# One product for the shared expert's hidden rows, tanh in place of a sigmoid, and a mean shift moved from GpSimd to ScalarE and VectorE

## The diff under test

In routing the gate's sigmoid on ScalarE becomes silu, so that one VectorE product with the up half gives the hidden rows where two products were needed (up times sigmoid, times gate). There are now two up banks and one gate bank in PSUM, where there were two gate banks and one up bank. TensorE does all four shared products at the turn's start; ScalarE does the first silu ahead of the attention norm and the second behind it; VectorE does the products early in its list. The score's sigmoid is computed as 0.5 tanh(x / 2) + 0.5, the last step on VectorE.

In the expert stage GpSimd computes the reciprocal deviation only. ScalarE multiplies it with the mean in a one-column copy, and VectorE subtracts that in the sum that it did before. The norm comes one turn later, with eight buffers where there were four. TensorE reads the expert numbers for four turns at once. Some waits that this makes needless are gone. ScalarE's first loop pass starts one pass later.

```diff
-        g_ps = [ps(f"d_g{i}", [P, W]) for i in range(2)]
-        u_ps = ps("d_u", [P, W])
+        g_ps = ps("d_g", [P, W])
+        u_ps = [ps(f"d_u{i}", [P, W]) for i in range(2)]
...
+                def gate_up(i):
+                    wait(pe, silu_done, 2 * c + i)
+                    pe.matmul(g_ps[:, :], lhsT=shared_w13[:, 0, i * P:(i + 1) * P], rhs=n4T[:, q, :], start=True, stop=True).then_inc(g_done, 1)
                     wait(pe, hid_done, 2 * c + i - 1)
+                    pe.matmul(u_ps[i][:, :], lhsT=shared_w13[:, 1, i * P:(i + 1) * P], rhs=n4T[:, q, :], start=True, stop=True).then_inc(u_done, 1)
...
-                    gate(0)
-                    up(0)
-                    gate(1)
+                    gate_up(0)
+                    gate_up(1)
...
-                if lo <= CHOOSE <= hi:
-                    up(1)
...
-                    dve.tensor_tensor(up_part[:, :], u_ps[:, :], gate_sig[:, i, :], ALU.mult).then_inc(part_done, 1)
...
-                    dve.tensor_tensor(shared_hidT[:, q, i, :], g_ps[i][:, :], up_part[:, :], ALU.mult).then_inc(hid_done, 1)
+                    dve.wait_ge(u_done, 2 * c + i + 1)
+                    dve.wait_ge(silu_done, 2 * c + i + 1)
+                    dve.tensor_tensor(shared_hidT[:, q, i, :], u_ps[i][:, :], gate_silu[:, i, :], ALU.mult).then_inc(hid_done, 1)
...
                     dve.reduce_max(top[:, q, :], logits, axis=AX.X).then_inc(top_done, 1)
+                    hidden(0)
+                    dve.wait_ge(top_done, c + 1)
+                    dve.tensor_tensor(is_top[:, :, :], logits, top[:, q, :].unsqueeze(2).to_broadcast([P, TILES, NE]), ALU.is_equal).then_inc(logits_read, 1)
+                if placing:
+                    dve.wait_ge(score_done, p + 1)
+                    dve.tensor_scalar(scored[:, :], score[:, par, :], 0.5, 0.5, ALU.mult, ALU.add).then_inc(scored_done, 1)
+                if choosing:
+                    hidden(1)
...
-                    act.activation(gate_sig[:, i, :], g_ps[i][:, :], ACT.Sigmoid).then_inc(sig_done, 1)
+                    act.activation(gate_silu[:, i, :], g_ps[:, :], ACT.Silu).then_inc(silu_done, 1)
+                if lo <= CHOOSE <= hi:
+                    activate(0)
                 if lo <= ADD <= hi:
...
+                if lo <= CHOOSE <= hi:
+                    activate(1)
                 if lo <= LOGITS <= hi:
...
-                    act.activation(score[:, q, :], top[:, q, :], ACT.Sigmoid).then_inc(score_done, 1)
+                    act.activation(score[:, q, :], top[:, q, :], ACT.Tanh, scale=0.5).then_inc(score_done, 1)
...
-        SLOTS, STORES, HELD = 16, 8, 4
+        SLOTS, STORES, HELD, NUMBERS = 16, 8, 8, 4
...
-        SCALE, ROWS_T, GATE_UP, HIDDEN_T, DOWN, BOTH, NORM, SUM, STORE = 0, 1, 2, 4, 5, 6, 9, 10, 11
+        SCALE, ROWS_T, GATE_UP, HIDDEN_T, DOWN, BOTH, NORM, SUM, STORE = 0, 1, 2, 4, 5, 6, 10, 11, 12
...
+                if n == 0:
+                    experts[:] = load_values(nc, mybir.EngineType.PE, tables[0:1, bass.ds(t + (P - DOWN), NUMBERS + DOWN - GATE_UP)], NE - 1)
+                down_expert, gate_expert = experts[n], experts[n + DOWN - GATE_UP]
...
-                    dve.tensor_tensor(final[:, store, :], final[:, store, :], taken[:, sum_slot, D:2 * D], ALU.add).then_inc(summed, 1)
+                    dve.scalar_tensor_tensor(final[:, store, :], final[:, store, :], shift[:, sum_slot % HELD:sum_slot % HELD + 1],
+                                             taken[:, sum_slot, D:2 * D], op0=ALU.subtract, op1=ALU.add).then_inc(summed, 1)
...
-                    wait_apart(pool, normed, u - HELD + 1, passed)
-                    pool.tensor_scalar(rstd[:, pair], moments[:, pair, 1], EPS, None, ALU.add)
-                    pool.tensor_scalar(shift[:, pair], moments[:, pair, 0], -1.0, None, ALU.mult).then_inc(var_eps, 2)
+                    pool.tensor_scalar(rstd[:, pair], moments[:, pair, 1], EPS, None, ALU.add).then_inc(var_eps, 2)
                     pool.wait_ge(var_eps, u + 1)
-                    pool.tensor_tensor(rstd[:, pair], rstd[:, pair], minus_half[:, 0:2], ALU.pow).then_inc(powed, 2)
-                    pool.wait_ge(powed, u + 1)
-                    pool.tensor_tensor(shift[:, pair], shift[:, pair], rstd[:, pair], ALU.mult).then_inc(rescaled, 2)
+                    pool.tensor_tensor(rstd[:, pair], rstd[:, pair], minus_half[:, 0:2], ALU.pow).then_inc(rescaled, 2)
...
-                    act.activation(final[:, norm_slot % STORES, :], both[:, held, :], ACT.Identity,
-                                   bias=shift[:, held:held + 1], scale=rstd[:, held:held + 1]).then_inc(normed, 1)
+                    act.activation(shift[:, held:held + 1], moments[:, held, 0:1], ACT.Copy, scale=rstd[:, held:held + 1])
+                    act.activation(final[:, norm_slot % STORES, :], both[:, held, :], ACT.Copy, scale=rstd[:, held:held + 1]).then_inc(normed, 1)
```

More of the change, by code:

```diff
@@ L29, with turns @@
 PI = float(np.float32(np.pi))
-def turns(engine, turn, units, skew, per_pass=2, load=None):
+def turns(engine, turn, units, skew, per_pass=2, load=None, apart=2):
     def run(t, n, lo, hi, loaded):
@@ L41, in run @@
             turn(t, n % per_pass, lo, hi, loaded)
-    first = -(-(skew + 2) // per_pass) * per_pass
+    first = -(-(skew + apart) // per_pass) * per_pass
     last = units - (units - first) % per_pass
@@ L840, in phase_route @@
         coef = sb("coef", [P, 2, 2, TILES])
-        gate_sig = sb("gate_sig", [P, 2, W])
-        up_part = sb("up_part", [P, W])
+        gate_silu = sb("gate_silu", [P, 2, W])
+        scored = sb("scored", [P, TILES])
         shared_hidT = sb("d_hidT", [P, 2, 2, W])
@@ L870, in phase_route @@
             sem("d_" + n) for n in ("tally", "carry", "ranked", "picked", "rank", "place", "start", "score", "coef_in", "coef"))
-        g_done, u_done, sig_done, part_done, hid_done, shared_done, shared_out = (
-            sem("d_" + n) for n in ("g", "u", "sig", "part", "hid", "shared", "shared_out"))
+        g_done, u_done, silu_done, scored_done, hid_done, shared_done, shared_out = (
+            sem("d_" + n) for n in ("g", "u", "silu", "scored", "hid", "shared", "shared_out"))
         scattered = [sem("d_scat0"), sem("d_scat1")]
@@ L925, in turn @@
                 c, p = t - CHOOSE, t - PLACE
-                def gate(i):
+                def gate_up(i):
+                    wait(pe, silu_done, 2 * c + i)
+                    pe.matmul(g_ps[:, :], lhsT=shared_w13[:, 0, i * P:(i + 1) * P], rhs=n4T[:, q, :], start=True, stop=True).then_inc(g_done, 1)
                     wait(pe, hid_done, 2 * c + i - 1)
[L930 to L935, removed]
+                    pe.matmul(u_ps[i][:, :], lhsT=shared_w13[:, 1, i * P:(i + 1) * P], rhs=n4T[:, q, :], start=True, stop=True).then_inc(u_done, 1)
                 if hi == LOGITS:
@@ L1014, in turn @@
                 c, p = t - CHOOSE, t - PLACE
-                def up_times_sig(i):
-                    dve.wait_ge(u_done, 2 * c + i + 1)
-                    dve.wait_ge(sig_done, 2 * c + i + 1)
-                    dve.tensor_tensor(up_part[:, :], u_ps[:, :], gate_sig[:, i, :], ALU.mult).then_inc(part_done, 1)
                 def hidden(i):
@@ L1025, in hidden @@
                         wait(dve, shared_done, c - 1)
-                    dve.wait_ge(part_done, 2 * c + i + 1)
-                    dve.tensor_tensor(shared_hidT[:, q, i, :], g_ps[i][:, :], up_part[:, :], ALU.mult).then_inc(hid_done, 1)
+                    dve.wait_ge(u_done, 2 * c + i + 1)
+                    dve.wait_ge(silu_done, 2 * c + i + 1)
+                    dve.tensor_tensor(shared_hidT[:, q, i, :], u_ps[i][:, :], gate_silu[:, i, :], ALU.mult).then_inc(hid_done, 1)
                 if hi == MEASURE:
@@ L1046, in turn @@
                 if placing:
-                    dve.wait_ge(score_done, p + 1)
                     dve.wait_ge(coef_in, p + 1)
@@ L1051, in turn @@
                     dve.tensor_copy(packed[:, par, :, TOKEN_AT].bitcast(I32), token[:, bass.ds(p * TILES, TILES)])
+                    dve.wait_ge(scored_done, p + 1)
                     dve.tensor_tensor(packed[:, par, :, SCALE_AT:SHIFT_AT + 1].rearrange("p k c -> p c k"), coef[:, par, :, :],
[L1053 to L1056, removed]
+                                      scored[:, :].unsqueeze(1).to_broadcast([P, 2, TILES]), ALU.mult).then_inc(coef_done, 1)
                 if placing:
@@ L1060, in turn @@
                 if choosing:
-                    up_times_sig(0)
                     dve.wait_ge(logits_read, c + 1)
@@ L1068, in turn @@
                 if choosing:
-                    hidden(0)
                     dve.wait_ge(chosen_done, 3 * c + 1)
@@ L1077, in turn @@
                     dve.tensor_scalar(chosen[:, :], chosen[:, :], float(NE + 1), None, ALU.max).then_inc(chosen_done, 1)
-                    up_times_sig(1)
                     dve.wait_ge(chosen_done, 3 * c + 3)
@@ L1083, in turn @@
```

(30 more changed lines are left out.)

## The computation

```python
def _swiglu(x, gw, uw, dw):
    return jax.nn.silu(x @ gw) * (x @ uw) @ dw
x = hidden_states.reshape(-1, h)
shared_out = _swiglu(x, shared_gate_w, shared_up_w, shared_down_w)
logits = x @ gate_w
topk_ids = jnp.argmax(logits, axis=-1)
scores = jax.nn.sigmoid(jnp.max(logits, axis=-1))[:, None]
sorted_x = (x * scores)[order]           # order: tokens sorted by expert
d = _grouped_mm(jax.nn.silu(g) * u, routed_down_w, tokens_per_expert)
return (shared_out + d[inv]).reshape(b, s, h)
...
x = x + _layernorm(_L1_ffn_ref(_layernorm(x), ...))
```

## Baseline

| | before |
|---|---|
| time, median of 3 runs (lowest, highest) | 1180.39 us (1179.5, 1182.09) |
| the profiled execution's own time, its span | 1176.58 us, 1174.8 us |
| PE, PEld busy share of the span | 75%, 48% |
| DVE, ACT, POOL busy share | 64%, 51%, 67% |
| granted clock of TensorE, mean | 0.877 |

### Profiler output for the unedited kernel

The page is one execution under the profiler, slowest core; times in us unless marked ns, Lnnn a source line. Parts: engine busy times, 40 slices in busy tenths (PEclk is TensorE's granted clock), DMA queues, the critical chain, the costliest instruction groups (busy, mean ns, idle before and its releaser), DMA issues. The chain is left out here.

```text
span 1174.8 us, 26481 instructions
## 1 busy us (share of the span) xinstructions
PE 881.8 (75%) x6851; PEld 565.6 (48%) x6852; DVE 747.8 (64%) x2399; ACT 604.6 (51%) x1339; POOL 785.0 (67%) x1171
## 2 busy tenths in 40 slices
PE   4577765379999999999999747777770877777770
PEld 1155544246666666666666535555550444444440
DVE  5347888537777777777777635888760466666661
ACT  6425544326566666666666515566440655555540
POOL 6257777657788888887888534777651266666664
PEclk9667887559999999999999856999895899999995
DMA  5000000043444444444444355443117222222210
GB/s 152 16 14 1 1 0 0 1 126 102 134 117 136 137 132 116 125 137 136 128 117 137 86 166 176 157 149 109 46 64 178 78 81 71 79 74 74 76 47 1
DMA packets 113552, 108.05 MB, mean 92 GB/s; under 512 B 13958, under 2 KB 106003, under 8 KB 113490
## 3 DMA queue, kind: packets, MB, share of 16 engines
q1 hardware_dynamic: 103746, 92.10, 27.6%
q0 software_dynamic: 6144, 12.71, 3.2%
q10 hardware_dynamic: 3600, 2.54, 1.0%
HBM read 31.49 MB, written 19.15 MB: 43 GB/s over the span
## 5 line engine op out<-in xcount | busy, mean ns | idle before, releaser
L755 ACT COPY second_sb<-s_ps 128x768 f32<-128x768 f32 x256 | 204.2, 798 | 117.6 <-PE s_ps L640 116.3
L706 DVE TENSOR_TENSOR prod<-s_ps,second_sb 128x768 f32<-128x768 f32 x256 | 232.9, 949 | 12.4 <-ACT second_sb L755 12.4
L737 POOL TENSOR_SCALAR_AFFINE_SELECT prod<-prod 128x512 f32<-128x512 f32 x256 | 162.4, 634 | 42.0 <-DVE prod L706 39.5
L698 DVE TENSOR_TENSOR rot_parts<-job_ps,rot_table 128x512 f32<-128x512 f32 x128 | 88.5, 692 | 125.2 <-PE job_ps L623 125.2
L623 PE MATMUL job_ps<-n_sb,wproj 128*128 (+1 forms) x512 | 154.1, 426 | 9.1 <-DVE rot_parts L698 8.2
L640 PE MATMUL s_ps<-queries,keys 32*128 32x256 f32 (+1 forms) x2048 | 147.5, 306 | 10.8 <-ACT second_sb L755 7.7
L640 PEld LDWEIGHTS s_ps<-queries,keys 32*128 32x128 f32 x2048 | 106.3, 189 | 84.7 <-ACT second_sb L755 70.4
L728 POOL TENSOR_TENSOR rot<-rot_parts 128x256 f32<-128x256 f32 x128 | 93.6, 731 | 62.7 <-DVE rot_parts L698 62.7
L1382 POOL DMA_INDIRECT out<-final,taken x96 | 97.8, 1019 | 52.4 <-issue 39.0
L653 PE MATMUL yT_ps<-prod,vpad 128*32 128x256 f32 (+1 forms) x2048 | 114.2, 342 | 12.8 <-POOL prod L737 12.8
L1310 PEld LDWEIGHTS res_ps<-w,hidT 128*128 128x128 f32 x384 | 50.8, 193 | 129.4 <-issue 129.4
(11 more groups left out here) (192 smaller groups left out, 1689.9 us busy)
## 6 DMA issues: line engine op xcount, KB each, us to landing
queries<-split SPq DMA_DIRECT2D x192, 128.0 KB, 2.4
keys<-split SPq DMA_DIRECT2D x192, 128.0 KB, 2.5
taken<-expert_rows SPq DMA_DIRECT2D x96, 129.5 KB, 2.1
x_sb<-in_L_attn_x SPq DMA_DIRECT2D x16, 256.0 KB, 2.8
xT<-n_sb SPq DMA_DIRECT2D x16, 256.0 KB, 2.4
yT<-n_sb SPq DMA_DIRECT2D x16, 256.0 KB
w<-in_routed_gate SPq DMA_DIRECT2D x16, 256.0 KB, 3.0
w<-in_routed_up SPq DMA_DIRECT2D x16, 256.0 KB, 3.1
```

The lines of the kernel that those rows point to most:

```text
L698: dve.tensor_tensor(parts[:, (k // 2) % 2, :, :], job_ps[:, :, :], table[:, :, :], ALU.mult).then_inc(job_out, 1)
L706: dve.tensor_tensor(prod[:, (k // 2) % 2, 2 * (k % 2):2 * (k % 2) + 2, 0:TRI], s1_ps[k % 2][:, :, 0:TRI], second[:, k % 2, :, :], ALU.mult ...
L737: pool.affine_select(tile, tile, pattern=[[0, 2 * J], [1, P]], compare_op=ALU.is_ge, fill=0.0, base=0, channel_multiplier=-1).then_inc(mas ...
L755: act.copy(second[:, k % 2, :, :], s2_ps[:, :, 0:TRI]).then_inc(second_out, 1)
```

## A guess before measuring

GpSimd's list was taken to bound the experts, and TensorE's wait for the one up bank to cost routing time. Experts 23 us plus routing 8 less 2 for the extra turn gave 29 us, so 1151 us, range 1138 to 1168.

## Timing with the edit

Run time went down by 2.5%.

| | before | after |
|---|---|---|
| time, median (lowest, highest) | 1179.95 us (1176.27, 1182.09), 4 runs | 1150.03 us (1147.85, 1151.65), 4 runs |
| ratio, 95% interval | | 0.9748 (0.9719 to 0.9778) |
| the profiled execution's own time, its span | 1176.58 us, 1174.8 us | 1150.5 us, 1148.8 us |

The change makes the kernel 2.5% faster. Three points of each trace cut the span into stretches: the start of routing's first out-projection, of the first scaled rows in the expert stage, and of the last output store. Stretches are differences of two of them. The stages ahead of routing are the same code in all kernels of this study, yet routing starts between 688.9 and 694.3 us, so the stretches compare better than the ends do. (Its pipeline is full, with scatters, only from about 740 us on.) The experiments' kernels stand in the table too, for later.

What follows compares the result with a forecast made beforehand.

Steps and rivals of the forecast that it cites:

- the longer pipeline: Expert stage: the extra turn at the end costs about 2 us.
- GpSimd paces the experts: Expert stage: GpSimd runs its list without real waits, 4.88 us a pair; the two instructions taken off save 0.6 us.
- A pair should then take about 4.26 us on GpSimd: Expert stage: GpSimd's list for a pair after the change; 4.35 us a pair was taken, 23 us gained.
- close, but not first: Expert stage: TensorE's own loop needs about 3.8 us a pair, so it does not set the pace.
- Its fewer register reads help there: Expert stage: fewer register reads on TensorE help its own loop; no separate size given.
- this wait goes: Routing: two up banks and one product for each half end TensorE's 2.19 us wait a turn for VectorE.
- Routing's size: Routing: a gain of 0.5 us a turn over 17 turns, 8 us.
- GpSimd's scatters and sums need nearly 9 us a turn: Routing: GpSimd's work in a turn, one reason why not all of the gain is kept.
- The way to the other side: Routing: silu and tanh share no table, 34 loads cost 44 us, time near 1203 us; chance of slower 0.06.

## Looking back

### Why the prediction was right

The time was forecast at 1151 us and came at 1150.03. That it came so near is in part luck. Two terms were wrong in opposite directions: between the traces routing gave 11.4 us where 8 were forecast, the experts 14.3 where 21 were (23 less 2 for the longer pipeline). These make 25.7 us and not the forecast 29; the medians differ by 29.9 us, mostly because the traced execution of the kernel before was 3.4 us quicker than its median. Within the experts a price that was too low and a loss that was forecast as a help covered each other.

**The main cause.** The gain has two halves. In the expert stage it comes from the mean's shift leaving GpSimd, whose list set the stage's pace: with the shift given back to GpSimd alone, and all else as changed, the kernel took 1166.4 us, and the expert stretch, from the first scaled rows to the last store, was 252.8 us, for 253.0 before the change and 238.7 after. In routing it comes from where the shared expert's products stand in the lists: with one up bank and the products at their old places it took 1162.9 us, and routing's stretch, from the first out-projection to the first scaled rows, was 222.8 us, for 220.1 before and 208.7 after. The one bank alone cost nothing (1149.1 us); the old places with two banks were not tried, and neither was the shift's move without the later norm and its eight buffers.

**GpSimd paces the experts: right; the price was too low.** The prediction read 4.88 us a pair of tiles without a wait, and took 0.3 us for each of the two instructions that go. They were worth 1.16 us a pair: the stretch from GpSimd's first norm instruction to its next store was 2.45 us with them and 1.29 us without, where that store waited for nothing. Most of this stood in the trace before: from the start of the shift's product to the start of the store behind it were 0.94 us (1059.32 to 1060.26).

**"A pair should then take about 4.26 us on GpSimd", TensorE "close, but not first": wrong.** After the change GpSimd waits for VectorE's moments and sums, by 0.5 to 1.4 us at a time, and a loop over three engines comes first: TensorE's down product and transpose, ScalarE's list up to silu, VectorE's list up to the addition of the shared part, and the down product two turns on. Without the batch of reads it takes 4.16 us for two turns. The prediction took all of TensorE's idle time off and was left with 1.9 us a turn, but part of that idle time belongs to this loop. It also gave ScalarE and VectorE room for what is added; the shift's one-column copy lies on the loop, and what it costs there was not tried. With the batch of reads a pair took 4.64 us (37.1 us for sixteen turns) where 4.35 were forecast.

**"Its fewer register reads help there": wrong, and the largest miss.** The prediction counted reads and didn't ask when they happen. There are hardly fewer, seven for four turns in place of eight. The two reads of one turn pass while TensorE would wait for VectorE anyway; a batch of seven doesn't fit, and each fourth turn took 2.8 us and longer, once in sixteen 3.5, where the others took 2.0 to 2.4. With two reads each turn put back alone the kernel took 1133.1 us, 17.0 us less than the change, and TensorE's longest wait ahead of the down product fell from 1.7 to 0.5 us. The Trainium skill's page "Perfetto Trace Analysis", section "Sequencer Loop", has each engine's sequencer read one instruction after the other and execute control instructions itself. That agrees with what is seen here, idle time ahead of a product that is put down to issue; how long one read takes, no row here shows.

**TensorE's 2.19 us wait for an up bank: "this wait goes". It went, but the second bank and the fewer products weren't the reason.** With one up bank alone the kernel took 1149.1 us. Nor was it VectorE's two products fewer: with each product done twice it took 1149.3 us. Before the change the release of the one bank stood on VectorE behind the token copy, and this copy took 1.5 to 1.8 us a turn where GpSimd summed x beside it, 0.16 us in two turns where it didn't. TensorE's second up product waited for that, and behind it stood what ScalarE packs and GpSimd scatters. Now the products stand ahead of the copy. The Trainium skill's page "SBUF — State Buffer", section "Who interferes with whom", says that a copy of VectorE in a two-port mode and a GpSimd instruction shut each other out for a whole instruction. The trace agrees in that the copy ends when GpSimd's sum of 1.27 us does; the copy's row begins 0.24 to 0.45 us ahead of the sum's, and why it isn't done by then no row shows. One turn of the kernel before, the copy and the sum, from timelines:

```profile
819.95 1.77 DVE L1051 COPY packed<-token 128x4 int32 x1
...
820.40 1.28 POOL L1162 TENSOR_TENSOR x_sb<-x_sb,z_n 128x512 f32 x1
```

**Routing's size: too low.** "GpSimd's scatters and sums need nearly 9 us a turn" was a little low: 9.48 us is now the shortest turn of the full pipeline, against 10.16. Between the starts of the logits, nine turns gave 6.9 us (91.6 to 84.8), 0.76 us a turn where 0.5 was forecast. The two turns where the last unit has entered the pipeline gave another 4.9 (24.6 to 19.7): before the change TensorE stood idle for 3.14 us there, its granted clock fell, and the turn after was slow too. The prediction left these turns out. Two windows show the clock, before and then after the change; in each row it is the third figure from the end:

```profile
832.00:838.00 6.00, 5.01 (x17) 3.87 (x18) 5.12 (x23) 0.96 (x4) 4.30 (x6) 0.50 0.14 47
```

```profile
826.00:832.00 6.00, 4.23 (x24) 4.24 (x24) 5.41 (x23) 2.88 (x10) 4.98 (x8) 0.72 0.26 90
```

0.50 is the lower of the two levels, 1.2 GHz, for all of the first window; in the second, 0.72, it held for a part of it, behind an idle time of 2.55 us.

**The way to the other side: it didn't come.** Silu and tanh share a table; from routing on there is one load of 1.283 us where there were two. **The longer pipeline**, forecast to cost 2 us at the end, cost 3.6 at its start: from the first scaled rows to the first store it took 25.2 us for 21.6. From the last scaled rows to the last store it took less than before, 22.7 us for 27.0.

### What to carry to other kernels

An instruction on an engine that never waits costs its busy time and the gaps beside it: read the price from start to start, not from its duration. Small reads that hide in a wait every turn can cost nothing, and gathered into one turn they cost their time; ask where they fall before counting them. When a part goes from the bound, ask what comes next, an engine or a loop over several, and look for what the same change adds to it.

### What the runs showed that was not expected

- GpSimd's indirect store follows its power instruction by 0.20 us, but the shift's product by 0.71 us. From start to start it is 0.92 and 0.90 us where no wait shows: the store came some 0.9 us after the start of what stood ahead of it, whether that was busy for 0.72 us or for 0.20. So a product of 0.20 us cost nearly 0.9.
- A batch of seven number reads on TensorE every fourth turn costs more than two reads every turn, 17.0 us over 96 tiles.
- In routing VectorE's doubled products, 21.9 us more of busy time, did not lengthen the stage.
- TensorE's granted clock fell after waits of 1.62, 2.55 and 3.14 us in the middle of a turn, and the transposes and products behind them took up to twice as long: an up product of two passes 2.0 to 2.1 us for 1.1. It didn't fall after each such wait: with the old places other waits of 1.62 us, and one of 2.78, were followed by an up product of 1.13 us.
